# Window attention block: GpSimd splits x ahead of P's normalising, and ScalarE makes both halves of that x in mid row

### Which function is being tuned?

```python
g = (bn_gamma / jnp.sqrt(bn_var + EPS))[None, :, None, None]
x = (x - bn_mean[None, :, None, None]) * g + bn_beta[None, :, None, None]
# windows of 7x7: (32, 256, 56, 56) -> b = 32*8*8 windows, xw (b, 256, 7, 7)
qk = jnp.einsum('oc,bchw->bohw', w_qk, xw).reshape(b, 2, NH, DH, hw)     # NH 4, DH 64, hw 49
q = qk[:, 0].transpose(0, 1, 3, 2)
k = qk[:, 1].transpose(0, 1, 3, 2)
v = jnp.einsum('oc,bchw->bohw', w_v, xw)
vh = v.reshape(b, NH, CMID // NH, hw).transpose(0, 1, 3, 2)
attn = jax.nn.softmax(jnp.einsum('bnqd,bnkd->bnqk', q, k) * scale, axis=-1)
x_spa = jnp.einsum('bnqk,bnkd->bnqd', attn, vh).transpose(0, 1, 3, 2).reshape(b, CMID, WS, WS)
c3, c5, c7 = _depthwise(v, w_conv3), _depthwise(v, w_conv5), _depthwise(v, w_conv7)
xc = x_spa * attn_w + c3 * c3_w + c5 * c5_w + c7 * c7_w + v
x = jnp.einsum('oc,bchw->bohw', w_proj, xc)      # after the windows are put back
return shortcut + x
```

### Which lines change?

GpSimd's split of row r + 2 moves from behind `p_low(i, r)` to ahead of `normalise_p(i, r)`. ScalarE, which made half 0 of that `xf` in the middle of its row and half 1 at its end, makes both in the middle.

```diff
@@ GpSimd
             split_xn(0, 1)
-            normalise_p(0, 0)
-            p_low(0, 0)
-            split_xn(0, 2)
             for i in range(B):
                 ahead = i + 1 < B
-                for r in range(1, N1):
+                for r in range(1 if i else 0, N1):
+                    if ahead or r + 2 < N1:
+                        split_xn(i, r + 2)
                     normalise_p(i, r)
                     p_low(i, r)
-                    if ahead or r + 2 < N1:
-                        split_xn(i, r + 2)
                 for r in range(N1):
                     xc_low(i, r)
@@ ScalarE
                     if r < N1 and (ahead or r + 2 < N1):
-                        normalise(i, r + 2, (0,))
+                        normalise(i, r + 2)
                     if i == 0 or r > 1:
                         p_high(i, r - 1)
...
                         v_high(i, r, (1,))
                         if r >= 2 and late_o:
                             read_o(i, r - 2)
-                        if ahead or r + 2 < N1:
-                            normalise(i, r + 2, (1,))
```

### What does the profiler show before the change?

One profiled execution on the slowest core, in us unless ns is written; L12 is line 12 of the kernel. 1 busy time (PEld: TensorE's weight loads), 2 busy tenths in 40 slices (PEclk: granted clock), 3 DMA queues, 4 the chain that ended last, 5 costly groups with the idle time before them and its releaser, 6 DMA issues.

```text
span 531.7 us, 26992 instructions; the slowest of 8 cores (520.8 to 531.7 us)
## 1 busy us (share of the span) xinstructions
PE 474.7 (89%) x12386; PEld 367.0 (69%) x12386; DVE 340.3 (64%) x673; ACT 315.1 (59%) x582; POOL 264.5 (50%) x275
## 2 busy tenths in 40 slices
PE   4788998989899899998899899987999989997994
PEld 4555766768767676777776677666966766777872
DVE  5577777743796667662686666762488667663693
ACT  7677888753535777762444687763353767752430
POOL 7545565550454675671345467554065465742130
PEclk9899999998999999998999999999899999997998
DMA  6534443433034466545024535547004353483007
GB/s 184 145 70 78 69 80 58 55 56 123 2 121 68 78 99 115 139 61 147 2 96 67 82 93 97 148 79 164 2 3 132 47 70 43 107 140 44 2 15 229
DMA packets 99522, 45.36 MB, mean 85 GB/s; under 512 B 70224, under 2 KB 99024, under 8 KB 99408
## 3 DMA queue, kind: packets, MB, share of 16 engines
q1 hardware_dynamic: 99408, 43.62, 40.2%
HBM read 13.99 MB, written 12.85 MB: 50 GB/s over the span
## 4 chain that ended last, share of the span: by engine, by line
PE 67%; issue 8%; POOL 7%; DVE 7%; ACT 5%; DMA 4%; SPq 1%; ACTq 0%; DVEq 0%
PE ps L531 18%; PE ps L544 13%; PE ps L660 11%; PE ps L619 8%; PE ps L592 7%; PE ps L638 4%; PE ps L569 3%; DMA pt<-ph 3%; DVE mx L957 2%; POOL xn L447 2%; POOL xn L443 2%; POOL ph L458 2%; PE ps L511 1%; DMA xb<-in_x 1%; ACT ph L783 1%
## 5 line engine op out<-in xcount | busy, mean ns | idle before, releaser
L531 PE MATMUL ps<-xn,wqk 128*128 128x392 f16 x768 | 142.9, 335 | 7.2 <-POOL xn L447 5.1
L452 POOL TENSOR_TENSOR Pn<-Pn,rs 128x392 f32<-128x392 f32 x64 | 54.1, 865 | 128.7 <-DVE rs L971 128.7
L531 PEld LDWEIGHTS ps<-xn,wqk 128*128 128x128 f16 x768 | 69.4, 96 | 60.4 <-POOL xn L447 6.1
L465 POOL TENSOR_TENSOR xc<-O,xc 128x392 f16<-128x392 f32 x47 | 43.1, 932 | 115.5 <-ACT xc L804 115.5
L544 PE MATMUL ps<-wv,xn 128*64 128x128 f16 x3072 | 95.6, 223 | 1.9 <-issue 1.9
L544 PEld LDWEIGHTS ps<-wv,xn 128*64 128x64 f16 x3072 | 89.4, 112 | 10.6 <-issue 9.7
L660 PE MATMUL ps<-xc,wp 128*128 128x392 f16 x384 | 68.3, 329 | 4.6 <-DVE xb L1004 2.5
L914 DVE SCALAR_TENSOR_TENSOR vc<-ps,vc 128x512 f16<-128x512 f32 x64 | 44.1, 690 | 41.7 <-ACT vc L769 41.2
L775 ACT ACTIVATE Pn<-Pn 128x392 f32<-128x392 f32 x64 | 34.4, 537 | 59.3 <-DVE Pn L962 59.3
L749 ACT ACTIVATE xf<-xb,bna 128x392 f32<-128x392 f32 x64 | 66.6, 1059 | 0.4 <-DMA xb<-in_x 0.4
L592 PEld LDWEIGHTS ps<-pt,vc 64*64 64x64 f16 x3072 | 49.5, 152 | 19.6 <-issue 14.4
(11 more groups left out here) (72 smaller groups left out, 611.0 us busy)
## 6 DMA issues: line engine op xcount, KB each, us to landing
out_x<-xb SPq DMA_DIRECT2D x12, 784.0 KB, 4.8
xb<-in_x SPq DMA_DIRECT2D x8, 784.0 KB, 7.3
xb<-in_x SPq DMA_DIRECT2D x6, 448.0 KB, 3.6
xb<-in_x SPq DMA_DIRECT2D x6, 336.0 KB, 3.4
out_x<-xb SPq DMA_DIRECT2D x2, 980.0 KB, 5.5
xb<-in_x SPq DMA_DIRECT2D x2, 588.0 KB, 8.7
out_x<-xb SPq DMA_DIRECT2D x2, 588.0 KB, 5.6
pt<-ph SPq DMA_TRANSPOSE x64, 4.2
```

The source lines that it names most:

```text
L452: nc.gpsimd.tensor_tensor(Pw[:, b], Pw[:, b], rs[:, b].unsqueeze(2).broadcast_to([P, N2, T]), ALU.mult).then_inc(p_ready, 1)
L465: nc.gpsimd.tensor_tensor(xc[:, 1, r % 2, :, t], O[:, :, r, t], xc[:, 0, r % 2, :, t], ALU.subtract).then_inc(xc_lo, 1)
L531: m = nc.tensor.matmul(tokens(qk_parts(0, g)[1]), wqk[:, u, kc, h * P:(h + 1) * P], xn[:, v, r % 2, kc, :, 0:T], start=(n == 0 and kc == 0 ...
```

### How fast was the old version?

| | before |
|---|---|
| time, median of 3 runs | 536.09 us (534.98 to 550.73) |
| profiled execution, its time | 533.52 us |
| span of its slowest core (of 8: 520.8 to 531.7) | 531.7 us |
| TensorE matmuls busy | 474.7 us (89%) |
| VectorE busy | 340.3 us (64%) |
| ScalarE busy | 315.1 us (59%) |
| GpSimd busy | 264.5 us (50%) |
| mean granted TensorE clock, cores | 0.975 to 0.993 |
| `xf` normalising L749 | 64 of 1059 ns |
| split L447, second half of it | 31 of 1631 ns |

### Did it help?

The kernel now needs 1.2% more time.

| | before | changed |
|---|---|---|
| time, median of 4 runs each | 536.57 us | 541.85 us (541.11 to 542.84) |
| ratio to before | | 1.0115, 95% interval 1.0078 to 1.0151 |
| profiled execution, its time | 533.52 us | 541.6 us |
| span of its slowest core | 531.7 us | 539.3 us |
| TensorE matmuls busy | 474.7 us | 479.4 us |

The kernel became 1.15% slower, some 5 us. In the changed kernel the lines of TensorE and ScalarE are numbered 3 lower (L531 is L528, L749 is L746), those of VectorE 5 lower; L330 and GpSimd's L443 to L465 stay.

The account below looks back on a forecast made before the run. TensorE was taken to bound the rows of an image; 536.1 us plus 5 us for late P minus 2 us of waits gone gave 539 us. Predicted was 538.5 us, 531 to 546 us in 8 of 10 cases.

Parts of the forecast that it names:

- The first image has longer rows, with slack.: First image's rows: they are longer and have slack, so no cost was entered for them in the sum.
- The 5.1 us go that TensorE waits for xn: TensorE's 10 waits for GpSimd's low half of xn, 5.1 us in all: nearly all can go with the earlier split.
- P comes 1.06 us later, and TensorE waits for it.: P's low halves and second transpose about 1.06 us later; P lands 0.6 us late, 0.3 us per row, some 5 us.
- Net of both in images two to four: 5 us lost, 2 us given back, 3 us slower.: Late P costs some 5 us in 16 rows of images two to four; waits gone in other rows return 2 us.
- The other side, 531 us, if P stays in time.: Strongest way to end not slower: transposes land sooner than 3.8 us, P stays in time, 5.1 us go in full: 531 us.

Follow-up runs that it names:

- the chip of the second group: Follow-up runs on another chip: kernel before unchanged, 541.69 us; changed kernel unchanged, ratio 1.0096; change in images two to four only, 1.0049; first image's half 1 behind taps, 1.0038.

### Why was the prediction right within its range and wrong in its parts?

The prediction was 538.5 us (531 to 546, most likely within 2%) against a time before of 536.1 us, that is 2.4 us slower; measured were 541.85 us and a ratio of 1.0115 (1.0078 to 1.0151), some 5 us. It lies in the range and on the forecast side, but the loss is twice the forecast, its larger part came from where the prediction had written none, and that the range held it is luck as far as the mechanism goes.

**The main cause of the measured outcome: in the first image TensorE waits for the convolution's taps.** ScalarE's second half of the normalising, about 1 us, was moved ahead of the high halves of the taps that ScalarE also writes, and TensorE may not build the second group of taps in a row before those of the first are out. The start of the first image's last attention moved from 118.90 to 123.93 us, 5.0 us, and the waits in front of the taps in that image rose from 0.7 to 4.3 us (mean over the cores), 3.6 of the 4.8 us by which all waits there rose. With that half moved behind the taps in the first image and everything else of the change kept, that image was as fast as before (120.19 us, against 120.48 before and 124.58 us changed, on one chip), and the kernel's ratio on that chip fell from 1.0096 (1.0052 to 1.0141) to 1.0038 (1.0000 to 1.0075).

Point by point:

- *"The first image has longer rows, with slack."* This is the step that failed: the first image was put at no cost. P did have slack there: with the second half put behind P's high halves, but still ahead of the taps', no core waited for P in that image, and TensorE still waited 2.5 us in front of the taps. The slack was read for P alone, while the same in-order list of ScalarE also feeds the taps. In a row of before, ScalarE was done with the first group's high halves 0.64 us before TensorE was done with q and k (68.19 against 68.83); 1 us more could not fit.
- *The 5.1 us go that TensorE waits for xn, the halves of x that GpSimd splits.* They went: no such wait is left in images two to four (4.9 us before, mean over the cores). The split is ready in time, and P's scaling is still released by the reciprocals (32 waits of 32 on the slowest core), not by the split. That depends on ScalarE's early half: with GpSimd's new order alone the split waited 109.2 us for the late half and the kernel stood at 1.0154.
- *P comes 1.06 us later, and TensorE waits for it.* Right in its mechanism: P's low halves wait 1.09 us for ScalarE instead of 0.27 us, and TensorE's waits for the transposed P in the rows of images two to four rose from 2.6 to 6.0 us on one chip (mean over the cores; 2.1 to 4.1 us on the chip of the main measurement). With the second half behind P's high halves they were 2.4 us. So these waits grew by 3.3 us there and by 2.0 us on the chip of the main measurement, where the prediction put the cost of the late P at some 5 us. Putting the landing behind the end of the issuing instruction was sound: in the changed kernel the chain of waits has an issue at 118.40 of 1.55 us and then, from 119.99, 5.07 us to the landing. The Trainium skill, "Perfetto Trace Analysis", section "Summary: the profiler window per engine type", says that the window shown for such a DMA leaves the data movement out; the trace agrees.
- *Net of both in images two to four: 5 us lost, 2 us given back, 3 us slower.* From the first image's last attention to the fourth image's the kernel lost 2.2 us on each of two chips (means over the cores, 365.4 to 367.7 and 371.3 to 373.5), so the size came out near, but not for the reason given. In the rows themselves, where the prediction had all 3 us, they lost 0.8 and 1.6 us, and TensorE's waits there went from 14.9 to 13.7 us on the first chip and from 15.5 to 16.0 us on the other. What grew is the time outside of waits, by 1.9 and 1.0 us, and with it goes a term that the prediction lacked: the granted clock in these rows was 0.982 instead of 0.989, and 0.983 instead of 0.988. Worked out as one minus the clock times the length of the rows, that is 1.5 and 1.1 us lost. The clock falls to 0.5 for some us at a time. Four of the five such falls in the second image's rows of the changed kernel come right behind waits for the late P, of 1.17 to 1.29 us, on cores 2 and 6 of the first chip and 0 and 1 of the other, all among the slower cores of their execution; no core of the kernel before has such a fall in those rows. One of them, timeline of TensorE on core 6 and its windows (busy time, granted clock, DMA share, GB/s):

```profile
213.75 2.21 PE L528 MATMUL ps<-xn,wqk 128*128 128x392 f16 x12
217.13 1.63 PE L589 MATMUL ps<-pt,vc 64*64 64x49 f16 x96 [1.17 <-DMA pt<-ph]
218.69 3.85 PE L528 MATMUL ps<-xn,wqk 128*128 128x392 f16 x12
...
205.00:218.00 13.00, 11.78 (x376) 1.00 0.58 139
218.00:222.00 4.00, 4.00 (x63) 0.62 0.13 27
```

  That the waits bring the falls is not shown: others, in the kernel before as well, come behind a wait named "issue".
- *The other side, 531 us, if P stays in time.* It does not follow. With ScalarE's second half behind P's high halves in all images, P was in time and no wait for xn was left, yet the ratio was 1.0096. The rows of images two to four took 212.0 us against 212.4 us of before (mean over the cores, from the first to the last attention of each image; the two on different chips), a difference inside the 211.7 to 212.4 us that the kernel before itself shows on two chips. So of 4.7 us of waits for xn hardly anything came back. Others took their place: "issue" in front of the scores or among them rose from 5.8 to 7.6 us, waits for v's low halves from 0.2 to 1.3 us, and the time outside of waits by 1.4 us, with a granted clock of 0.978 instead of 0.988 in these rows (2.2 us by the same working). Why "issue" grew wasn't tried.

### What carries over to other kernels?

Before an operation is moved ahead in an engine's list, list everything that the engine does behind the new place, in every stage that uses this code, and read the slack of each: here one place in a loop served P in all images and the taps in the first only, and the taps had 0.64 us where 1 us was put in. The sum of waits for one releaser was here no more than an upper bound on what its removal brings: of 4.7 us hardly anything came back even with P in time. And an early consumer needs its producer early: test both halves of such a change apart, since each alone was a loss here (1.0154 and 1.0117).

### What did the runs show of the hardware?

Executions differ in the granted clock of their first third. The two profiled ones of the main measurement ran at 0.92 to 1.0 (means over the cores) in all stretches of the first 165 us; in those on the chips of the experiments most cores stood at 0.81 from about 15 us until then, the kernel before as well, and at 1.0 in most of the rows after it. A q-and-k group of 12 matmuls took 2.59 us at 0.81 and 2.21 us at 1.0. The Trainium skill, "TensorE: Matmul & The Clock Gate", Part 1, tells of a peak-current limiter that sets a die to 13/16 of the clock, 0.8125; the level agrees with 0.81. The Trainium skill has it, in the same place, hold for the whole die while the load lasts; here the clock came back to 1.0 with the rows of the second image, at the same kind of load, and in one execution of the kernel before cores 0 and 1 stood at 1.0 while cores 2 and 3 of the same die stood at 0.81. There the measurement decides. The loss of the first image was much alike at both clocks, 5.0 us at about 0.99 and 4.1 us at 0.81.

TensorE's clock also falls to half for some us within the rows: the 12 matmuls of q and k took 3.85 us across such a fall against 2.21 us at 1.0. Near the end of the fourth image's rows, between about 470 and 505 us, every core of every profiled execution has one. Where more come, the core is slow: after 190 us the three slowest cores of the changed kernel on the first chip lost 9.3 us each that way (one minus the clock, summed), against 6.7 us as the mean of its eight cores and 4.0 us as that of the kernel before; on the chip of the second group the means are 6.7 and 5.4 us.

An "issue" in front of a group can hide a semaphore: the waits at L508 are put down to "issue", yet in the rows shown they end 0.2 us after ScalarE's last tap and vanish when ScalarE's half is moved.
